# x3 stored at once, the shared result added by an accumulating transfer, and deeper buffers for turned x and row ends

### Which function is being tuned?

```python
x = x + attn(layernorm(x))          # time mixing, then channel mixing
x = x + xattn(w, u, layernorm(x), ctx)   # a scan over time; this sum is x3
# third layer, on xt = layernorm(x3), T = 2048 tokens, H = 256, I = 640
scores = sigmoid(xt @ w_router.T)                   # 8 experts
topk_w, topk_i = top_k(scores, 2); topk_w /= topk_w.sum(-1)
routed = sum over the two chosen e of topk_w * ((silu(xt @ wg[e].T) * (xt @ wu[e].T)) @ wd[e].T)
shared = sum over j = 0, 1 of (silu(xt @ sg[j].T) * (xt @ su[j].T)) @ sd[j].T
out = x3 + routed + shared
```

### What does the change do?

x3 has one buffer and is stored as soon as it is formed. ScalarE copies the shared result out of PSUM into shared_y, and a transfer on GpSimd's queue adds it to the output. Turned shared x (xs) has three buffers. Row ends, sums and indices of blocks have six buffers, and the wait for a store moves from the row ends to the scaled result, which keeps three buffers. The last expert's weights are loaded in three parts behind the first x loads of the block loop. All engines have a new order of steps, and the PSUM banks are dealt out anew.

```diff
-        x3 = [kept(f"x3_{k}", tokmaj) for k in range(2)]
-        xs = [kept(f"xs_{k}", [P, 2 * HC, NS, P], F16) for k in range(2)]
+        x3, shared_y = kept("x3", tokmaj), kept("shared_y", tokmaj)
+        xs = [kept(f"xs_{k}", [P, 2 * HC, NS, P], F16) for k in range(3)]
...
-            ends=[kept(f"m_ends{k}", [P, 2, 2]) for k in range(2)], sum=[kept(f"m_sum{k}", [P, 2]) for k in range(3)],
-            to=[kept(f"m_to{k}", [P, 1], U32) for k in range(3)])
+            ends=[kept(f"m_ends{k}", [P, 2, 2]) for k in range(UNROLL)], sum=[kept(f"m_sum{k}", [P, 2]) for k in range(UNROLL)],
+            to=[kept(f"m_to{k}", [P, 1], U32) for k in range(UNROLL)])
...
             def turn_shared_x(i):
                 sp.wait_ge(S["d_low"], i + 1)
-                after(sp, S["e_u"], i - 1, E_STEPS)
+                after(sp, S["e_u"], i - 2, E_STEPS)
...
-            def store_base(i):
-                sp.wait_ge(S["e_base"], i + 1)
-                sp.dma_start(out_items[:, i * NS:(i + 1) * NS, :], x3[i % 2][:]).then_inc(S["base_out"], 16)
+            def store_x3(i):
+                sp.wait_ge(S["d_x3"], i + 1)
+                sp.dma_start(out_items[:, i * NS:(i + 1) * NS, :], x3[:]).then_inc(S["base_out"], 16)
...
+            def load_last_expert(part):
+                if part == 0:
+                    for j in range(PIECES):
+                        sp.wait_ge(S["pair_out"][j], 16 * E_R)
+                    sp.wait_ge(S["d_xf"], ITEMS)
+                    sp.wait_ge(S["d_x3"], ITEMS)
+                n = EXPERT_COLS // GROUPS_FROM
+                at = (E_R - 1) * EXPERT_COLS + part * n
+                sp.dma_start(W[:, E_R - 1, :, part * n:(part + 1) * n], pairs_dram[:, :, at:at + n]).then_inc(S["b_weights"][1], 16)
+
+            def load_x(b, at6):
+                k = at6 % 2
                 if not isinstance(b, int) or b >= 2:
-                    wait_apart(sp, (S["b_gu"], (b - 1) * 3), (S["b_sum"], b - 1))
+                    wait_apart(sp, (S["b_gu"], (b - 1) * 3))
+                if not isinstance(b, int) or b >= UNROLL:
+                    wait_apart(sp, (S["b_sum"], b - UNROLL + 1))
...
             for b in range(GROUPS_FROM):
-                load_x(b + 2, b % 2)
+                load_x(b + 2, (b + 2) % UNROLL)
+                load_last_expert(b)
                 turn_h(b, b % 2)
...
+            def add_shared(i):
+                pool.wait_ge(S["e_base"], i + 1)
+                pool.wait_ge(S["base_out"], 16 * (i + 1))
+                g.dma_start(out_items[:, i * NS:(i + 1) * NS, :], shared_y[:], accum_op=ALU.add).then_inc(S["shared_out"], 16)
...
+            d_rs(5); c_rs(7); r_scatter(1); add_shared(1); d_rs4(5); d_rs(6); r_scatter(2); add_shared(2); d_rs(7); d_rs4(6)
+            add_shared(3); add_shared(4); d_rs4(7); add_shared(5); r_scatter(3); add_shared(6); add_shared(7)
...
-            pool.wait_ge(S["base_out"], 16 * ITEMS)
+            pool.wait_ge(S["shared_out"], 16 * ITEMS)
...
+            def e_base(i):
+                act.wait_ge(S["e_down"], (i + 1) * E_STEPS)
+                after(act, S["shared_out"], i, 16)
+                act_fn(shared_y[:], pE.rearrange("p (n h) -> p n h", n=NS), ACT.Identity).then_inc(S["e_base"], 1)
...
             def d_x3(i):
                 dve.wait_ge(S["d_yT"], i + 1)
-                after(dve, S["base_out"], i - 1, 16)
-                v.tensor_tensor(x3[i % 2][:], D["x2"][i % 2][:], pD.rearrange("p (n h) -> p n h", n=NS), ALU.add).then_inc(S["d_x3"], 1)
+                after(dve, S["base_out"], i, 16)
+                after(dve, S["d_xf"], i)
+                v.tensor_tensor(x3[:], D["x2"][i % 2][:], pD.rearrange("p (n h) -> p n h", n=NS), ALU.add).then_inc(S["d_x3"], 1)
...
-            def e_base(i):
-                dve.wait_ge(S["e_down"], (i + 1) * E_STEPS)
-                dve.wait_ge(S["d_xf"], i + 1)
-                v.tensor_tensor(x3[i % 2][:], x3[i % 2][:], pE.rearrange("p (n h) -> p n h", n=NS), ALU.add).then_inc(S["e_base"], 1)
-
-            def row_ends_of(b, k, third):
-                n = 16 * (b // 2 + 1) if isinstance(b, int) else 8 * (b - k) + 16
-                dve.wait_ge(S["b_ends"][k], n)
-                if not isinstance(b, int) or b > 2:
-                    dve.wait_ge(S["acc_out"], (b - 2) * 16)
-                    dve.wait_ge(S["b_y"], b - 2)
-                v.tensor_tensor(M["sum"][third][:], M["ends"][k][:, 0, :], M["ends"][k][:, 1, :], ALU.add).then_inc(S["b_sum"], 1)
+            def row_ends_of(b, at6, round_of_buffers):
+                dve.wait_ge(S["b_ends"][at6], 16 * round_of_buffers + 16)
+                if not isinstance(b, int) or b >= UNROLL:
+                    dve.wait_ge(S["b_y"], b - UNROLL + 1)
+                    dve.wait_ge(S["acc_out"], (b - UNROLL + 1) * 16)
+                v.tensor_tensor(M["sum"][at6][:], M["ends"][at6][:, 0, :], M["ends"][at6][:, 1, :], ALU.add).then_inc(S["b_sum"], 1)
...
-            def take_y(b, k, third):
+            def take_y(b, at6):
+                if not isinstance(b, int) or b > 2:
+                    dve.wait_ge(S["acc_out"], (b - 2) * 16)
                 dve.wait_ge(S["b_down"], b + 1)
-                v.tensor_scalar(M["y"][third][:], pY[k], M["sum"][third][:, 0:1], None, ALU.mult).then_inc(S["b_y"], 1)
+                v.tensor_scalar(M["y"][at6 % 3][:], pY[at6 % 2], M["sum"][at6][:, 0:1], None, ALU.mult).then_inc(S["b_y"], 1)
```

More of the change, by code:

```diff
@@ L81, in build @@
         S["b_weights"] = [held.enter_context(nc.semaphore(f"b_weights{k}")) for k in range(2)]
-        for n in ("b_in", "b_ends", "b_hT", "shared_x"):
+        S["b_ends"] = [held.enter_context(nc.semaphore(f"b_ends{k}")) for k in range(UNROLL)]
+        S["shared_x"] = [held.enter_context(nc.semaphore(f"shared_x{k}")) for k in range(3)]
+        for n in ("b_in", "b_hT"):
             S[n] = [held.enter_context(nc.semaphore(f"{n}{k}")) for k in range(2)]
@@ L222, in wait_apart @@
         def wait_apart(eng, *waits):
-            waited = S["waited_" + {nc.vector.engine: "dve", nc.gpsimd.engine: "pool", nc.sync.engine: "sp"}[eng.engine]]
             for sem, n in waits:
                 eng.wait_ge(sem, n)
-                eng.sem_inc(waited, 1)
+                eng.sem_inc(S["waited"], 1)
         def halves(ap):
@@ new lines, in _ @@
+            zero_rows(2)(0); zero_rows(3)(0); zero_rows(7)(0); zero_rows(0)(0); zero_rows(5)(0); zero_rows(4)(0); zero_rows(1)(0)
+            load_raw(1)(1); zero_rows(6)(1); zero_rows(2)(1); load_x_item(2); load_residual_x(1); zero_rows(3)(1); load_raw(2)(0)
+            zero_rows(7)(1); zero_rows(0)(1); zero_rows(5)(1); zero_rows(4)(1); zero_rows(1)(1); zero_rows(6)(2); zero_rows(2)(2)
+            zero_rows(3)(2); load_raw(3)(1); zero_rows(7)(2); load_x_item(3); load_raw(0)(1); zero_rows(0)(2); zero_rows(5)(2)
@@ new lines, in _ @@
+            zero_rows(4)(2); zero_rows(1)(2); load_residual_x(2); zero_rows(6)(3); zero_rows(2)(3); zero_rows(3)(3)
+            zero_rows(7)(3); zero_rows(0)(3); zero_rows(5)(3); zero_rows(4)(3); zero_rows(1)(3); load_ctx(1); load_x_item(4)
+            load_raw(2)(1); load_raw(1)(2); store_x3(0); load_residual_x(3); turn_shared_x(0); load_raw(0)(2); store_pair(1)(2)
+            load_raw(3)(2); load_ctx(2); load_x_item(5); load_raw(1)(3); store_pair(3)(2); store_x3(1); load_residual_x(4)
+            store_pair(0)(2); load_raw(2)(2); turn_shared_x(1); load_raw(3)(3); store_pair(1)(3); load_raw(0)(3); store_pair(2)(2)
@@ new lines, in _ @@
+            load_ctx(3); load_x_item(6); store_x3(2); load_residual_x(5); store_pair(0)(3); load_raw(2)(3); store_pair(3)(3)
+            load_raw(1)(4); turn_shared_x(2); load_raw(0)(4); store_pair(2)(3); store_pair(1)(4); load_raw(3)(4); load_ctx(4)
+            load_x_item(7); store_pair(3)(4); load_raw(1)(5); store_x3(3); load_residual_x(6); store_pair(0)(4); load_raw(2)(4)
+            turn_shared_x(3); store_pair(1)(5); load_raw(3)(5); load_ctx(5); load_raw(1)(6); store_pair(3)(5); store_x3(4)
@@ new lines, in _ @@
+            load_raw(3)(6); store_pair(1)(6); load_residual_x(7); load_raw(1)(7); store_pair(3)(6); load_weights(1)
+            load_weights(0); store_pair(2)(4); load_raw(0)(5); load_ctx(6); store_pair(1)(7); load_raw(3)(7); turn_shared_x(4)
+            store_pair(0)(5); load_raw(2)(5); store_x3(5); store_pair(3)(7); load_raw(1)(8); turn_shared_x(5); load_raw(0)(6)
+            store_pair(2)(5); store_pair(1)(8); load_raw(3)(8); load_weights(2); load_weights(3); load_ctx(7); store_pair(0)(6)
@@ L396, in constants, with then, rsqrt @@
                 iota(counts[:, 0, :], [[CAPACITY, E_R]])
[L398 to L403, removed]
+            steps = {}
+            def then(chain, op):
+                op.then_inc(S[chain], 1)
+                steps[chain] = steps.get(chain, 0) + 1
+            def rsqrt(mv, r, chain, ready):
+                then(chain, g.tensor_scalar(r[:, 0, :], mv[:, :, 1], EPS, 1.0, ALU.add, ALU.mult))
```

(130 more changed lines are left out.)

198 lines of the change are left out of this document (50 added, 148 removed).

### What did one profiled run look like?

The page is one execution under the profiler, slowest core; times in us unless marked ns, Lnnn a source line. Parts: engine busy times, 40 slices in busy tenths (PEclk is TensorE's granted clock), DMA queues, the critical chain, the costliest instruction groups (busy, mean ns, idle before and its releaser), DMA issues.

```text
span 691.4 us, 12766 instructions
## 1 busy us (share of the span) xinstructions
PE 591.4 (86%) x3815; PEld 457.1 (66%) x3816; DVE 420.0 (61%) x821; ACT 379.4 (55%) x646; POOL 181.5 (26%) x257
## 2 busy tenths in 40 slices
PE   1599789999999998999897989698898889898971
PEld 1477568788888887888686768355455545554641
DVE  3453876889888887787996977234444433344430
ACT  5687978877898886876947453132232222222220
POOL 3212433032703234012231004012222222222222
PEclk9999889999999999999999799899999999999995
DMA  6999523271362623386499795846566666645653
GB/s 219 403 397 349 216 72 91 61 183 46 92 189 91 201 97 113 89 302 201 140 303 394 200 318 182 177 83 92 92 102 102 98 104 103 103 77 102 104 88 42
DMA packets 125471, 110.91 MB, mean 160 GB/s; under 512 B 95472, under 2 KB 108656, under 8 KB 125040
## 3 DMA queue, kind: packets, MB, share of 16 engines
q1 hardware_dynamic: 118272, 100.85, 50.7%
q0 software_dynamic: 7152, 9.44, 8.4%
HBM read 45.19 MB, written 45.09 MB: 131 GB/s over the span
## 4 chain that ended last, share of the span: by engine, by line
PE 49%; DMA 25%; issue 9%; DVE 7%; ACT 6%; SPq 1%; POOL 1%; POOLq 1%; DVEq 0%; ACTq 0%
DMA out<-m_y,m_to 21%; PE psum L1197 14%; PE psum L1102 12%; PE psum L1095 12%; PE psum L1223 6%; DVE m_y L1020 2%; PE psum L1089 2%; DMA xs<-xrow 2%; DMA m_x<-rows 1%; DVE m_to L1001 1%; PE psum L1231 1%; SPq L253 1%; DVE m_sum L999 1%; PE psum L1233 1%; PE psum L1232 1%
## 5 line engine op out<-in xcount | busy, mean ns | idle before, releaser
L1197 PE MATMUL psum<-xs,Ws 128*128 128x256 f16 x960 | 117.3, 280 | 4.6 <-ACT g_sg L629 2.1
L466 POOL DMA_INDIRECT out<-m_y,m_to x39 | 60.6, 1555 | 198.7 <-DVE m_y L1020 191.9
L1231 PE MATMUL psum<-W,m_x 128*128 x234 | 82.8, 354 | 33.3 <-issue 16.8
L1197 PEld LDWEIGHTS psum<-xs,Ws 128*128 128x128 f16 x960 | 95.8, 100 | 21.5 <-issue 2.9
L1233 PE MATMUL psum<-W,m_x 128*128 x234 | 82.4, 352 | 0.0
L1232 PE MATMUL psum<-W,m_x 128*128 x234 | 82.3, 352 | 0.0
L1231 PEld LDWEIGHTS psum<-W,m_x 128*128 128x128 f16 x234 | 23.2, 99 | 68.4 <-issue 52.7
L655 ACT ACTIVATE m_sg<-psum 128x512 f32<-128x512 f32 x39 | 23.3, 597 | 73.5 <-PE psum L1233 73.5
L999 DVE TENSOR_TENSOR m_sum<-m_ends 128x2 f32<-128x2 f32 x39 | 6.3, 160 | 93.9 <-DMA out<-m_y,m_to 93.9
L1095 PE MATMUL psum<-c_mk_,aw_c 128*128 128x256 f32 x256 | 60.4, 381 | 2.0 <-DVE g_h L977 1.2
L1231 PE MATMUL psum<-W,m_hT 128*128 x195 | 54.3, 279 | 7.5 <-DMA m_hT<-m_parts 7.5
(11 more groups left out here) (213 smaller groups left out, 1220.9 us busy)
## 6 DMA issues: line engine op xcount, KB each, us to landing
raw<-expert_w SPq DMA_DIRECT2D x40, 480.0 KB, 4.2
rows<-zeros SPq DMA_DIRECT2D x32, 544.0 KB, 11.7
pairs<-pair SPq DMA_DIRECT2D x32, 480.0 KB, 4.9
W<-pairs SPq DMA_DIRECT2D x8, 1920.0 KB, 9.7
xin<-x SPq DMA_DIRECT2D x8, 256.0 KB, 3.5
xres<-x SPq DMA_DIRECT2D x8, 256.0 KB, 4.4
ctxin<-ctx SPq DMA_DIRECT2D x8, 256.0 KB, 4.2
out<-x SPq DMA_DIRECT2D x8, 256.0 KB, 4.1
```

The costliest lines, as they stand in the source:

```text
L466: g.indirect_dma_start(out=out, out_offset=bass.IndirectOffsetOnAxis(ap=M["to"][third][:], axis=0), in_=M["y"][third][:], in_offset=None, ...
L1197: last = pe.matmul(ps[:, m * TOK:(m + 1) * TOK], Ws[:, s, part, at:at + P], x_part[c], start=(c == 0 and part == 0 and x_part is high), st ...
L1231: pe.matmul(ps, x_of(0, c), w_of(0, c), start=(c == 0), stop=False)
```

### How long did it take before?

| | |
|---|---|
| time, median of 3 runs | 691.91 us (690.4 to 694.44) |
| profiled execution | 693.17 us, its span 691.4 us |
| busy: TensorE, VectorE, ScalarE, GpSimd | 591.4, 420.0, 379.4, 181.5 us |
| chain that ended last, by engine | TensorE 49%, DMA 25%, issue 9%, VectorE 7%, ScalarE 6% |
| its largest link | accumulating stores of blocks, 21% |
| granted TensorE clock, mean | 0.955 |
| DMA | 110.91 MB, 160 GB/s |

### Faster or slower?

The kernel now needs 4.1% less time.

The kernel after takes 665.21 us (median of 4 runs, 662.53 to 666.12), the kernel before on the same chip 693.17 us (690.4 to 694.99). The ratio is 0.9593, 95% interval 0.9547 to 0.964: 4.1% faster, about 28 us.

A forecast was written before the change was run, and what follows sets the result against it. The prediction took the blocks to be held by a chain from one accumulating store to the next, 5.80 us each, with TensorE binding after the change. Its terms summed as 692 - 17 - 4 - 5 = 666 us, range 652 to 681.

The forecast's parts named there:

- What leaves the loop: Routed experts' blocks: row sum, indices and scaled result, 1.06 us, leave the store-to-store chain, leaving 3.94 + 0.77 = 4.7 us.
- TensorE then binds: Routed experts' blocks: 5.0 us busy plus 0.4 us idle charged to issue, about 5.35 us; gain 0.45 us in 38 periods, 17 us.
- The freed load of x brings no new wait: Block loop: the transposed load of x no longer waits for a sum that waits for a store; no new wait expected there.
- The start of the blocks, 4 us: First blocks: the last expert's load in three parts behind the x loads shortens a 7.28 us load of x, saving 4 us.
- The stage before the blocks, 5 us: Before the blocks: third buffer of turned x, earlier stores, one VectorE addition fewer per item give about 5 us, least certain.
- The way to slower: First stage: GpSimd held behind a shared store, new orders cost more than 25 us, time 700 us; slower by over 0.5%: 0.06.

### Why the prediction held, and which of its terms did not

The prediction was 666 us (652 to 681), the time is 665.21 us. The main cause is the one it named, and it is now isolated: in the blocks of the routed experts, consecutive accumulating stores were linked through VectorE's row sum, indices and scaled result. The wait for the newest store stood ahead of all three; now the first two do not wait for it, and the scaled result of a block waits only for the store three blocks back. The old kernel with nothing but this block part (six buffers, the moved wait, the freed load) took 658.11 us against 689.46 us, all of the gain and a little more. In the kernel after, with the load of x tied to the row sum as before, the place of the wait alone made the difference between 670.32 us and 696.36 us (on two chips: 0.968 and 1.012 of the kernel before on each).

That the forecast fell within 1 us of the result is luck. Of the three terms of the sum, one was half its size, one had the wrong cause, and one the wrong sign: against the profiled executions the blocks gave 13.5 us more than forecast and the stage before them 9.3 us less, and these errors nearly cancel.

- **What leaves the loop: right.** Sum, indices and scaled result, 1.06 us from landing to the end of the result, were to leave the chain. In the kernel after, a store follows the last landing by 0.79 us with no VectorE step between. What was left of the chain was put at 3.94 + 0.77 = 4.7 us; it measured 4.26 + 0.82 = 5.08 us (means from the fifth store on), as stores took longer to land than the 4.02 us (mean) of the kernel before. The steady period fell from 5.98 to 5.08 us.

- **"TensorE then binds" at 5.35 us per block, hence 17 us: wrong.** The stores still set the pace. In 32 of the 34 steady periods the next store was issued at most 0.80 us behind the last landing, and the scaled result had been ready for a median of 1.8 us. The steady part of the blocks gave 30.5 us, 0.90 us per period in place of 0.45. Of the missing 0.45 us, 0.18 was the base: 5.80 us was one quiet pair of stores, the mean of the steady part was 5.98. The other 0.27 was the floor: TensorE's idle time charged to issue, 0.4 us per block, was added to its busy 5.0 us as if it were fixed. That idle time shrank with the chain (waits by issue between 455 and 650 us fell from 15.7 to 7.6 us), and TensorE ran 57.20 busy us in 60 at a period of 5.08, or 4.8 us per block. A floor was read from time that only filled the slack of another chain.

- **The freed load of x brings no new wait: right, and it is a small share.** Tying only the load to the row sum again took 670.32 us against 665.91 us, 4.4 us. Its sign depends on the chain: with the store wait back on the row ends, the freed load made the kernel 21 us slower (717.59 against 696.36 us).

- **The start of the blocks, 4 us: the size held, the cause did not.** From the first block matmul to the fifth store the kernel after needs 4.5 us less (46.1 and 41.7 us). But this was put down to the last expert's weights loaded in three parts. With them issued in one go ahead of the loads it took 38.2 us and the kernel 664.09 us; the old kernel with only the block part, and the old single load, took 39.9 us. The block waits shorten the start too; the spread load is worth nothing measurable. The trace shows where its gain went: the load of x that had taken 7.28 us now landed in 2.7 us, but the copies of h issued right behind the three parts took 5.3, 5.4 and 8.5 us, the last of them in the chain of waits. With the weights in one go, the first two copies of h took 3.4 us each and that load of x 4.98 us.

```profile
457.38 8.49 DMA m_hT<-m_parts
```

- **The stage before the blocks, 5 us: wrong sign.** It ends 4.3 us later (438.60 against 434.34 us), and in five more traces of kernels with the new orders at 439.2 to 443.9 us, while the old order with the block part ends at 432.69. On one chip the old kernel with the block part alone took 658.11 us (656.79 to 660.4) and the kernel after with the last expert in one go 664.09 us (662.48 to 664.66). TensorE's waits in the first 438 us show where the new order is thin. The kernel after:

```profile
PE psum L1112 <- ACT xf L521: 10.0, 3, 5.6
```

  TensorE turns the normalised x3 (xf) earlier in its order than the chain x3, statistics, GpSimd's square root and ScalarE's scaling delivers it; it waited 10.0 us for it in three places, 5.6 us in one. No such wait stands in the kernel before. Between 120 and 240 us TensorE was busy for 109.19 us in place of 117.46 (granted clock 0.96 in place of 0.99). Much of that came back later (360 to 430 us: 69.73 in place of 61.57), but up to 430 us TensorE had still been busy for 377.74 us where the kernel before had 381.66, 3.9 us less and close to the 4.3 us of the loss. The order alone was not exchanged in a run, so these waits are the likely cause of the loss and not a shown one.

- **The way to slower, GpSimd held behind shared stores: not seen at that size.** GpSimd stood idle for 40.8 us in all ahead of six of the eight shared transfers, waiting for the copy out of PSUM, and the stage cost 4 us, not 25. The last of them was issued at 438.6 us, and none took over 8.2 us to land, so they were out of the way before the first routed result was stored (454.18 us), as forecast.

As each store waits for the landing of the one before, the time to land is the largest part of the period. The Trainium skill, page "DMA: Bandwidth & Descriptors", section "Anatomy of one DMA — SWDGE (gpsimd) path", puts a transfer issued from GpSimd at about 2.0 us fixed plus its bytes over 436 GB/s, the fixed part mostly the receipt of the last write. For the 128 rows of 1 KB that makes an estimate of 2.3 us. The trace is longer, 3.9 us, of which the instruction on GpSimd is 1.55 us; the measurement decides. How much of the rest comes from the bytes no run here shows, as all these stores have one size.

### What carries over to other kernels?

In a chain of ordered transfers, look at what stands between one landing and the next issue. Everything there that does not need the landing (here a sum, indices and a scaling, 1.06 us of 5.98) belongs ahead of the wait, and costs only a few small buffers. When you set the floor that remains, take the other engine's busy time and leave out its idle time, as that shrank here with the chain, and take the period as a mean over many. Even then ask which of the two is longer: here busy TensorE time was 4.8 us per block and the store chain 5.08. Measure the start of a stage from its own first instruction and over several rounds: the first store moved by 4.5 us between two traces of the same kernel (454.18 and 458.65 us), but 4.1 us of that was already there at the first block matmul (438.60 and 442.70 us).

### What did the runs show of the hardware that was not expected?

An accumulating store of the same 128 rows landed in a median of 3.9 us in the kernels that had the chain through VectorE and the tied load, 4.2 to 4.3 us in those with a period of 5.1 to 5.3 us, and 4.6 us with the chain and the free load. In that last kernel (period 6.57 us) the transposed copy of h was issued at the very time of the store, and the load of x three microseconds into it. The same holds for 33 of its 39 stores: the copy of h was issued within 0.06 us of them. Its queue and GpSimd, in the timeline:

```profile
551.16 1.55 POOL L486 DMA_INDIRECT out<-m_y,m_to  x1 [5.12 <-DVE m_y L1044]
551.19 1.29 SPq L324 DMA_TRANSPOSE m_hT<-m_parts  x1
...
554.14 1.20 SPq L316 DMA_TRANSPOSE m_x<-rows  x1
```

In the kernel before, the load of x was issued 0.95 us ahead of the store and the copy of h 1.1 us behind it:

```profile
545.85 1.22 SPq L301 DMA_TRANSPOSE m_x<-rows  x1
...
546.80 1.55 POOL L466 DMA_INDIRECT out<-m_y,m_to  x1 [4.62 <-DVE m_y L1020]
...
547.90 1.35 SPq L309 DMA_TRANSPOSE m_hT<-m_parts  x1
```

0.7 us more per store over 38 periods is 27 us, enough for the 21 us between the kernel with that chain and the free load and the one with that chain and the tied load. So the moment at which other transfers start mattered here almost as much as the place of the wait. The Trainium skill, same page, section "Issuing engines are not separate DMA queues", says that transfers of all issuing engines run on the same 16 DMA engines and interleave; the longer landings agree with that. Which of the two transfers stretches the store no run tried alone, but the end of the kernel before points to the copy of h. There the loads of x are over (the last was issued at 660.16 us). Copies of h were issued within 0.05 us of the first two of these stores (at 667.08 and 673.83 us), and none beside the third:

```profile
667.11 4.76 DMA out<-m_y,m_to
673.87 4.50 DMA out<-m_y,m_to
679.16 3.78 DMA out<-m_y,m_to
```
